# A selective-scan block on one Trainium2 core: decays made two slots ahead, copies of B and C spread over slots, a new order in the opening

## The chip, the cores and the metric

The kernel runs on one core of a Trainium2 chip. The metric is the device time of one execution in microseconds (us). The engines are TensorE (PE; its weight loads are PEld), VectorE (DVE), ScalarE (ACT), GpSimd (POOL) and SyncE (SP), which issues the DMAs.

## The reference

`x` has 8 batches of 1024 positions by 128 channels, f32. Each batch is normalised, scanned in both directions, and multiplied by a gate:

```python
xn = _layernorm(x, axis=-1)
# one direction (the other on the reversed sequence, with weights of its own)
delta, Bm, Cm = split(xn @ x_proj_w.T, [32, 48])          # 32 + 16 + 16
delta  = softplus(delta @ dt_proj_w.T + dt_proj_b)
h[t]   = exp(delta * A) * h[t-1] + delta * Bm * xn        # 128 channels x 16 states
y      = sum over states of h * Cm  + D * xn
g      = silu(three-layer network with weights +1 or -1 of xn)
out    = x + (y_forward + y_backward) * g
```

## The kernel before

**Units and slots.** A batch has 128 channels, 16 states and 2 directions, that is 4096 rows of 1024 positions: 32 units `s` of 128 rows (32 channels by 4 states), 0 to 15 forward and 16 to 31 backward. Each engine has a program of its own over slots `s` (`units`, one per engine). Slots run from 9 (`LEAD`) to 40, so that the end of one batch overlaps the start of the next; `U + n` is slot n of the next batch (`U` is 32). `units` is called for an opening (section `opening`), 7 times for the loop (`looped`) and for the `closing`.

**One unit.** ACT makes the decay exp(delta A) (`decay`, L498). PE copies B to the rows of the unit in the PSUM tile `inner[s % 2]` (`replicate_B`, L742). DVE multiplies it by u, which is delta times x (`input_term`, L650), and scans (`scan`, L663). POOL multiplies the states by C (`times_C`, L408, one slot later). Every fourth slot PE sums four units into `y` (`sum_states`, L752). For 8 units, 5, 7, 13, 15, 21, 23, 29 and 31 (`POOLED`), POOL makes the input term from a copy of B in SBUF (`B_copy`), two to three slots earlier; then no `replicate_B` is needed, and ACT writes the decay into `inner[s % 2]`. Other decays go to a ring `a` of three buffers, so a decay waits for the scan of the third normal unit before it; a pooled one waits for the scan two units before.

**Order on the engines.** Each engine works its list strictly as written. In slot s, ACT before makes the decay of unit s+1, then empties the PSUM banks of the slot's background steps (`evacuate`), then does `silu` (slot 16, with two table loads), `rough_rstd` (12) or `normalise` (14). PE in slot s issues `replicate_B` of unit s+1 (it waits for the scan of unit s-1), `sum_states` where s is 3 modulo 4, and then the background steps, one after the other.

**Background steps** (`shorts` and `nets`) prepare the next batch and feed C to this one, through two PSUM banks `work[0]` and `work[1]`. Before a step PE waits until ACT has emptied the bank's last user (`bank_free`). "turn" transposes x; "delta" is the projection (ACT applies softplus, with a table load before and after); "BC0", "BC1", "BC2" are a chain that splits B and C into three bf16 parts, each made after ACT has emptied the one before; "C" copies C for four units to `C_rep`, "Bcopy" copies B to `B_copy`, each in two halves of 512 columns; "net0", "net1", "net2" are the gate's network; "store" transposes the result, and DVE adds x (`add_residual`, L674). A tuple such as `(20,)` or `(24, 24, 25, 25)` names the slots of a step's parts.

**Opening.** SP loads x, the A tables, biases, skips, scales and network weights. DVE normalises the first batch. The opening uses the same `shorts` list and `first_nets`. SP replicates delta and u over states by DMA (`d_rep`, `u_rep`, 512 KB each).

Of the kernel before, what the change touches and what calls it, by code (L numbers as in the profile page):

```python
# [8 lines left out]
ALU = mybir.AluOpType  # L9
# [3 lines left out]
BANK = 512  # L13
# [12 lines left out]
def build_scan_and_gate(nc, x, x_proj, dt_proj, dt_bias, A_log, D_skip, k0, k1, k2, scales, out):  # L26
# [11 lines left out]
    TILES = L // P  # L38
# [27 lines left out]
    def parts_of_bc(slot, ahead, arg, half, bank):  # L66
        return [(slot, ahead, f"BC{t}", arg, half, bank) for t in range(PARTS)]

# [3 lines left out]
    def weave(*streams):  # L72
        steps = []
        for n in range(max(map(len, streams))):
# [19 lines left out]
    first_nets = ([((20 + m,), 1, "net0", m, 0, 0) for m in range(FM)]  # L94
# [5 lines left out]
    AT = dict(statistics=9, aggregate=11, rough_rstd=12, newton=13, normalise=14, silu=16, u_0=22, u_1=24,  # L100
# [3 lines left out]
    class Section:  # L104
# [3 lines left out]
        def __init__(self, aheads, nets):  # L108
# [12 lines left out]
    opening = Section((1,), first_nets)  # L121
    looped = Section((0, 1), nets)
    closing = Section((0,), nets)
    assert all(a[1:] == b[1:] for a, b in zip(opening.last, looped.last))

    with ExitStack() as ctx:
# [68 lines left out]
        a_loaded = sem("a_loaded")  # L195
        small_loaded = sem("small_loaded")
# [78 lines left out]
        def _(sp):  # L275
# [32 lines left out]
            for d in range(2):  # L308
                for k in range(QUADS):
                    sp.dma_start(a_nat[k * QUADS:(k + 1) * QUADS, d, :].rearrange("g (c s) -> g c s", s=SS),  # L310
                                 A_log[d][:, k * SS:(k + 1) * SS].rearrange("(g c) s -> g c s", c=Q))\
                        .then_inc(a_loaded, 16)
            for d in range(2):
                sp.dma_start(bias_dt[:, d:d + 1], dt_bias[d].rearrange("(p a) -> p a", a=1)).then_inc(small_loaded, 16)
                sp.dma_start(skips[:, d:d + 1], D_skip[d].rearrange("(p a) -> p a", a=1)).then_inc(small_loaded, 16)
# [148 lines left out]
        def _(act):  # L464
# [5 lines left out]
            def finish_constants():  # L470
                act.wait_ge(setup_full, 3)
                act.activation(neg_A[:].rearrange("p d g -> p (d g)"), inner[1][:, BANK:BANK + 2 * GROUPS], ACT.Exp)\
                    .then_inc(neg_A_step, 1)
                act.wait_ge(neg_A_step, 1)
                act.mul(neg_A[:], neg_A[:], -1.0).then_inc(neg_A_step, 1)

                act.mul(s_net[:, 0:1], s_in[:, 0:1], 4.0)
# [23 lines left out]
            def evacuate(b, step, arg, half, bank, use):  # L501
# [7 lines left out]
                elif step == "delta":  # L509
                    for g in range(QUADS):  # L510
                        after(act, d_loaded[arg][g], 16 * b)
                    act.activation(delta[:, arg, cols(half)], src[:], ACT.Softplus, bias=bias_dt[:, arg:arg + 1])\
# [32 lines left out]
            def normalise(b):  # L545

                after(act, rstd_ready, b + 1)
                for j in range(TILES):
                    last = act.activation(x_in[:, j, :], x_in[:, j, :], ACT.Identity, scale=rstd[:, j:j + 1],  # L549
                                          bias=shift[:, j:j + 1])  # L550
                last.then_inc(xn_ready, 1)

            def units(i, sec, first, last, now=True, following=True):
                for s in range(first, last):
                    if (now and s + 1 < UNITS) or (following and s + 1 >= UNITS):
                        decay(*((i, s + 1) if s + 1 < UNITS else (i + 1, s + 1 - UNITS)))
# [7 lines left out]
                    if s == AT["rough_rstd"] and following:  # L564
                        rough_rstd(i + 1)
                        if not now:
                            act.wait_ge(small_loaded, 16 * 7)
                    if s == AT["normalise"] and following and now:
                        normalise(i + 1)
# [8 lines left out]
        def _(dve):  # L578
# [28 lines left out]
            def first_normalise():  # L607

                dve.wait_ge(rstd_ready, 1)
                for j in range(TILES):  # L610
                    last = dve.tensor_scalar(x_in[:, j, :], x_in[:, j, :], rstd[:, j:j + 1], shift[:, j:j + 1],
                                             ALU.mult, ALU.add)
                last.then_inc(xn_ready, 1)

            def take_projections():

                dve.wait_ge(setup_full, 1)
                dve.tensor_copy(dtT[:].rearrange("r d m -> r (d m)"), inner[0][0:R, BANK:BANK + 2 * D])
                for d in range(2):
# [4 lines left out]
                dve.wait_ge(setup_full, 2)  # L624
                dve.tensor_copy(w_delta[:].rearrange("r d m -> r (d m)"), inner[1][:, 0:2 * D])\
                    .then_inc(setup_taken, 1)

            def finish_weights():
# [5 lines left out]
                dve.wait_ge(small_loaded, 16 * 7)  # L634
# [43 lines left out]
            def units(i, sec, first, last, now=True, following=True):  # L678
                for s in range(first, last):
                    if s == AT["aggregate"] and following:  # L680
                        after(dve, stats_ready, i + 2)
                        after(dve, xn_ready, i + 1)
# [28 lines left out]
        def _(pe):  # L711
# [15 lines left out]
            def first_decay_rates():  # L727
# [5 lines left out]
                pe.wait_ge(setup_taken, 2)  # L733
# [91 lines left out]
            def units(i, sec, first, last, now=True, following=True):  # L825
                for s in range(first, last):
# [11 lines left out]
                    for step, t, before, n in sec.parts_in[s]:  # L838
                        _, ahead, what, arg, half, bank = step
                        if not now and t == 0:  # L840
                            if what == "delta" and arg == 0 and half == 0:
                                first_weights()
# [48 lines left out]
```

## Time and profile before

| what | us |
|---|---|
| median of 3 runs | 1033.36 |
| lowest, highest | 1021.92, 1033.38 |
| the profiled execution: its own time | 1028.2 |
| its span, first to last instruction | 1026.4 |

The profile is of one execution. Idle time that the profile puts down to an engine stands in square brackets in the timeline rows, with what ended it. "issue" is idle time that no recorded event explains. PEclk is TensorE's granted clock, 1.0 being 2.4 GHz and 0.5 being 1.2 GHz. An f32 matmul leaves two records.

### The profile page before, as it was taken

What the parts mean: (1) busy time and instruction counts of PE and PEld (TensorE: products, weight loads), DVE (VectorE), ACT (ScalarE), POOL (GpSimd) and SP (SyncE); (2) the same over time, 40 slices, a digit from 0 to 9 for tenths busy, and PEclk for the clock granted to TensorE, in tenths of its full rate; (3) what the DMA queues carried; (4) which work ended last, traced back from release to release, by engine and by line L of the source; (5) the groups of instructions that cost most, each with busy time, mean ns of one, the idle gap of its engine ahead of it and who ended that gap; (6) DMA issues with size and microseconds to landing.
All of it is one profiled execution on the core that took longest, in us unless ns stands there. A gap on an engine that the chain in (4) does not pass through costs nothing.

```text
span 1026.4 us, 8785 instructions
## 1 busy us (share of the span) xinstructions
PE 814.5 (79%) x2730; PEld 272.5 (27%) x2730; DVE 848.4 (83%) x623; ACT 635.1 (62%) x854; POOL 796.0 (78%) x412
## 2 busy tenths in 40 slices
PE   4788788886888779886888878888788877988654
PEld 2223222222223222322232322232222322232211
DVE  4358879897898959988799977989689896998995
ACT  3455876568565676648755586656756567565551
POOL 2256879887897878968898777978879687897885
PEclk9699889999899979999999987999889997999865
DMA  4921346343181452614453332714408144261300
GB/s 77 190 63 17 86 82 129 78 75 84 27 164 42 82 103 37 128 42 102 82 111 89 61 81 50 156 49 82 98 8 161 42 82 82 38 127 47 76 1 20
DMA packets 47406, 80.84 MB, mean 79 GB/s; under 512 B 5504, under 2 KB 30976, under 8 KB 47360
## 3 DMA queue, kind: packets, MB, share of 16 engines
q1 hardware_dynamic: 46912, 80.18, 38.2%
q8 instruction: 22, 0.36, 0.1%
q14 instruction: 24, 0.20, 0.1%
q10 hardware_dynamic: 448, 0.10, 0.0%
HBM read 8.97 MB, written 4.19 MB: 13 GB/s over the span
## 4 chain that ended last, share of the span: by engine, by line
PE 36%; DVE 23%; issue 19%; ACT 15%; POOL 6%; DMA 0%; POOLq 0%; DVEq 0%; ACTq 0%
DVE h L663 12%; PE work L808 10%; DVE inner L650 8%; PE y L752 7%; PE work L803 4%; PE work L782 4%; POOL ch L408 3%; PE inner L742 3%; ACT C_rep L522 3%; PE work L794 2%; POOL bx_sb L420 2%; PE work L784 2%; ACT a L498 2%; ACT x_in L549 2%; ACT h L527 2%
## 5 line engine op out<-in xcount | busy, mean ns | idle before, releaser
L408 POOL TENSOR_TENSOR ch<-h,C_rep 128x1024 f32<-128x1024 f32 x256 | 601.6, 2361 | 198.9 <-DVE h L663 198.9
L663 DVE TENSOR_TENSOR_SCAN h<-a,inner 128x1024 f32<-128x1024 f32 x192 | 439.1, 2287 | 49.0 <-issue 28.4
L650 DVE TENSOR_TENSOR inner<-u_rep,inner 128x1024 f32<-128x1024 f32 x192 | 233.0, 1214 | 65.5 <-PE inner L742 65.0
L808 PE MATMUL work<-h,w 128*128 128x512 f32 x512 | 256.2, 611 | 16.4 <-ACT h L529 12.1
L498 ACT ACTIVATE a<-d_rep,neg_A 128x1024 f32<-128x1024 f32 x192 | 218.0, 1145 | 0.7
L663 DVE TENSOR_TENSOR_SCAN h<-inner,bx_sb 128x1024 f32<-128x1024 f32 x64 | 145.7, 2276 | 33.8 <-ACT inner L498 28.4
L742 PE MATMUL inner<-bc_parts,pick 96*128 96x512 bf16 x384 | 121.5, 400 | 45.2 <-DVE h L663 45.1
L420 POOL TENSOR_TENSOR bx_sb<-u_rep,B_copy 128x1024 f32<-128x1024 f32 x64 | 150.9, 2358 | 0.0
L752 PE MATMUL y<-ch,gather 128*32 128x512 f32 x1024 | 145.0, 690 | 7.3 <-POOL ch L408 7.3
L808 PEld LDWEIGHTS work<-h,w 128*128 128x128 f32 x512 | 94.5, 194 | 109.3 <-issue 61.0
L522 ACT COPY C_rep<-work 128x512 f32<-128x512 f32 x128 | 74.7, 584 | 55.8 <-PE work L794 55.3
L498 ACT ACTIVATE inner<-d_rep,neg_A 128x1024 f32<-128x1024 f32 x64 | 71.4, 1115 | 42.0 <-DVE h L663 42.0
L529 ACT ACTIVATE h<-work,s_net 128x512 f32<-128x512 f32 x64 | 44.0, 687 | 84.3 <-PE work L808 84.3
L794 PE MATMUL work<-bc_parts,pick 96*128 96x512 bf16 x128 | 53.3, 417 | 44.1 <-ACT C_rep L522 32.9
L803 PE MATMUL work<-xnT,w 128*128 128x512 f32 x128 | 79.8, 710 | 8.6 <-ACT h L529 3.2
L519 ACT CAST bc_parts<-work 32x512 bf16<-32x512 f32 x96 | 55.2, 575 | 39.8 <-PE work L784 20.0
L525 ACT COPY B_copy<-work 128x512 f32<-128x512 f32 x64 | 37.3, 583 | 65.2 <-PE work L800 65.2
L742 PEld LDWEIGHTS inner<-bc_parts,pick 96*128 96x128 bf16 x384 | 34.2, 100 | 140.9 <-DVE h L663 84.5
L782 PE MATMUL work<-xnT,w_delta 128*128 128x512 f32 x64 | 45.9, 877 | 25.5 <-ACT xnT L508 24.9
L815 PE MATMUL work<-h,w 128*128 128x512 f32 x128 | 62.3, 598 | 0.6 <-ACT h L527 0.6
L527 ACT ACTIVATE h<-work,s_net 128x512 f32<-128x512 f32 x64 | 44.0, 688 | 28.6 <-PE work L803 28.5
L752 PEld LDWEIGHTS y<-ch,gather 128*32 128x32 f32 x1024 | 29.1, 119 | 88.2 <-issue 78.7
(85 smaller groups left out, 477.2 us busy)
## 6 DMA issues: line engine op xcount, KB each, us to landing
d_rep<-delta SPq DMA_DIRECT2D x64, 512.0 KB, 9.1
u_rep<-u SPq DMA_DIRECT2D x64, 512.0 KB, 7.8
x_in<-in_x SPq DMA_DIRECT2D x8, 512.0 KB, 3.7
x_res<-in_x SPq DMA_DIRECT2D x8, 512.0 KB, 3.6
out<-x_res SPq DMA_DIRECT2D x16, 256.0 KB, 2.3
ch<-in_k SPq DMA_DIRECT2D x1, 256.0 KB, 3.5
a_nat<-in_A_log SPq DMA_DIRECT2D x8, 2.0 KB
ch<-in_k SPq DMA_DIRECT2D x1, 128.0 KB, 3.4
```

Of the source, the lines that this page charges most:

```text
L408: pool.tensor_tensor(ch[:, s % NCG, :], h[:, s % NH, :], C_rep[:, s // QUADS % NC, :], ALU.mult)\
L420: pool.tensor_tensor(bx_sb[:, m % NX, :], u_rep[:, s % QUADS, :], B_copy[:], ALU.mult)\
L498: act.activation(dst, d_rep[:, d * QUADS + k % QUADS, :], ACT.Exp, scale=neg_A[:, d, k:k + 1])\
L522: act.copy(C_rep[:, arg % NC, cols(half)], src[:]).then_inc(C_ready, 1)
L650: dve.tensor_tensor(inner[s % 2][:], u_rep[:, s % QUADS, :], inner[s % 2][:], ALU.mult)\
L663: dve.tensor_tensor_scan(h[:, s % NH, t], decays[:, t], terms[:, t], 0.0, ALU.mult, ALU.add)\
L742: last = pe.matmul(inner[s % 2][:, cols(half)], pick[:, s % GROUPS // QUADS, :], bc_parts[:, d, cols(half)], start=True, stop=True)
L752: last = pe.matmul(y[q * Q:(q + 1) * Q, cols(half)], gather[:], ch[:, (s - QUADS + 1 + q) % NCG, cols(half)], start=False, stop=(s == UNIT ...
L782: last = pe.matmul(dst[:], w_delta[:, arg, :], xnT[:, cols(half)], start=True, stop=True)
L794: last = pe.matmul(dst[:], pick[:, QUADS + arg % QUADS, :], bc_parts[:, d, cols(half)], start=True, stop=True)
L803: last = pe.matmul(dst[:], w0[:, arg * P:(arg + 1) * P], xnT[:, cols(half)], start=True, stop=True)
L808: last = pe.matmul(dst[:], w1[:, t, arg * P:(arg + 1) * P], h1[:, t, :], start=(t == 0), stop=(t == FM - 1))
```

## The change

1. ACT's decays: normal units are made two slots ahead, pooled ones still one slot ahead (`decays_in`). In slots 4, 6, 12, 14, 20, 22, 28 and 30 two decays stand ahead of the slot's evacuations, in slots 3, 5, 11, 13, 19, 21, 27 and 29 none, in the others one.
2. Halves of C and B copies, and the parts of the BC chains, get slots of their own instead of one slot for all.
3. The opening has a list of its own: the BC chain runs in both halves on both banks right after the first delta, then the second delta, C and B copies, then net0 (slots 25 to 28 instead of 20 to 23).
4. `normalise` is done in two pieces, slots 14 and 15, with a signal for each; "turn" waits for its own half.
5. In the opening the bias loads move ahead of the A tables and have a semaphore of their own, ACT's wait for the small loads moves from slot 12 to `finish_constants`, and DVE takes the projections in two pieces around the normalising.

```diff
-    shorts = (pair((10,), 0, "C", 3) + pair((14,), 0, "C", 4) + pair((15,), 0, "Bcopy", 2)
+    def halves(slots, ahead, step, arg):
+        return [((slots[half],), ahead, step, arg, half, 1) for half in range(HALVES)]
+
+    def chain(slots, ahead, arg, half, bank=1):
+        return [((slots[t],), ahead, f"BC{t}", arg, half, bank) for t in range(PARTS)]
+
+    shorts = (halves((10, 11), 0, "C", 3) + halves((14, 15), 0, "C", 4) + halves((16, 16), 0, "Bcopy", 2)
               + pair((17,), 1, "turn", 0, (1, 0)) + pair((18,), 1, "delta", 0, (1, 0))
-              + pair((18,), 1, "delta", 1, (1, 0)) + pair((19,), 0, "C", 5)
-              + parts_of_bc((20,), 1, 0, 0, 1) + parts_of_bc((21,), 1, 0, 1, 1)
-              + pair((22,), 0, "C", 6) + pair((23,), 0, "Bcopy", 3) + pair((26,), 0, "C", 7)
-              + pair((30,), 1, "C", 0) + pair((31,), 1, "Bcopy", 0)
-              + parts_of_bc((U + 1,), 1, 1, 0, 1) + pair((U + 2,), 1, "C", 1) + parts_of_bc((U + 3,), 1, 1, 1, 1)
-              + pair((U + 6,), 0, "store", 0) + pair((U + 6,), 1, "C", 2) + pair((U + 7,), 1, "Bcopy", 1))
+              + pair((18,), 1, "delta", 1, (1, 0)) + halves((19, 20), 0, "C", 5)
+              + chain((20, 21, 21), 1, 0, 0) + chain((22, 22, 23), 1, 0, 1)
+              + halves((23, 24), 0, "C", 6) + halves((24, 25), 0, "Bcopy", 3) + halves((26, 27), 0, "C", 7)
+              + halves((30, 31), 1, "C", 0) + halves((31, U), 1, "Bcopy", 0)
+              + chain((U, U + 1, U + 1), 1, 1, 0) + halves((U + 2, U + 2), 1, "C", 1)
+              + chain((U + 3, U + 3, U + 4), 1, 1, 1) + halves((U + 5, U + 5), 1, "Bcopy", 1)
+              + halves((U + 6, U + 6), 0, "store", 0) + halves((U + 7, U + 8), 1, "C", 2))
+
+    first_shorts = (pair((17,), 1, "turn", 0, (1, 0)) + pair((18,), 1, "delta", 0, (1, 0))
+                    + [((19 + t,), 1, f"BC{t}", 0, half, 1 - half) for t in range(PARTS) for half in range(HALVES)]
+                    + pair((22,), 1, "delta", 1, (1, 0)) + pair((23,), 1, "C", 0, (1, 0))
+                    + pair((24,), 1, "Bcopy", 0, (1, 0))
...
-    first_nets = ([((20 + m,), 1, "net0", m, 0, 0) for m in range(FM)]
+    first_nets = ([((25 + m,), 1, "net0", m, 0, 0) for m in range(FM)]
...
+            def decays_in(s):
+
+                return [s + n for n in (1, 2) if ((s + n) % UNITS in POOLED) == (n == 1)]
...
-                    if (now and s + 1 < UNITS) or (following and s + 1 >= UNITS):
-                        decay(*((i, s + 1) if s + 1 < UNITS else (i + 1, s + 1 - UNITS)))
+                    for r in decays_in(s):
+                        if (now and r < UNITS) or (following and r >= UNITS):
+                            decay(*((i, r) if r < UNITS else (i + 1, r - UNITS)))
...
-                    if s == AT["normalise"] and following and now:
-                        normalise(i + 1)
+                    if s in AT["normalise"] and following and now:
+                        normalise(i + 1, AT["normalise"].index(s))
...
                     if s == AT["aggregate"] and following:
                         aggregate(i + 1)
                         if not now:
+                            take_projections()
                             first_inverse()
                             first_normalise()
-                            take_projections()
+                            take_weights()
                             first_u()
...
-                    if half == 0:
-                        after(pe, xn_ready, b + 1)
+                    after(pe, xn_ready, HALVES * b + half + 1)
```

## Rows read from the trace of the kernel before

**Rows 1.** The page: busy time, and POOL's group of products with C.

```profile
span 1026.4 us, 8785 instructions
...
PE 814.5 (79%) x2730; PEld 272.5 (27%) x2730; DVE 848.4 (83%) x623; ACT 635.1 (62%) x854; POOL 796.0 (78%) x412
...
L408 POOL TENSOR_TENSOR ch<-h,C_rep 128x1024 f32<-128x1024 f32 x256 | 601.6, 2361 | 198.9 <-DVE h L663 198.9
```

**Rows 2.** Stretches: from:to, length, busy us (instructions) by engine, PEclk, DMA share, GB/s.

```profile
656.50:779.30 122.80, 101.04 (x341) 33.85 (x340) 104.79 (x75) 79.43 (x108) 99.51 (x51) 0.92 0.39 81
...
743.00:753.00 10.00, 8.54 (x19) 2.10 (x21) 6.27 (x5) 6.56 (x10) 5.17 (x3) 0.50 0.14 40
```

**Rows 3.** Timeline of DVE, sixth batch: start, us, instruction [idle before <- what ended it].

```profile
689.75 1.23 DVE L650 TENSOR_TENSOR inner<-u_rep,inner 128x1024 f32<-128x1024 f32 x1 [1.67 <-PE inner L742]
...
711.28 2.26 DVE L663 TENSOR_TENSOR_SCAN h<-inner,bx_sb 128x1024 f32<-128x1024 f32 x1
...
715.81 2.29 DVE L663 TENSOR_TENSOR_SCAN h<-a,inner 128x1024 f32<-128x1024 f32 x1 [1.15 <-issue]
...
725.28 2.29 DVE L663 TENSOR_TENSOR_SCAN h<-a,inner 128x1024 f32<-128x1024 f32 x1 [2.57 <-issue]
...
731.84 1.23 DVE L650 TENSOR_TENSOR inner<-u_rep,inner 128x1024 f32<-128x1024 f32 x1 [0.82 <-PE inner L742]
734.65 2.29 DVE L663 TENSOR_TENSOR_SCAN h<-a,inner 128x1024 f32<-128x1024 f32 x1 [1.57 <-ACT a L498]
...
742.12 1.23 DVE L650 TENSOR_TENSOR inner<-u_rep,inner 128x1024 f32<-128x1024 f32 x1 [2.62 <-PE inner L742]
...
749.03 2.29 DVE L663 TENSOR_TENSOR_SCAN h<-inner,bx_sb 128x1024 f32<-128x1024 f32 x1 [3.33 <-ACT inner L498]
...
757.75 2.29 DVE L663 TENSOR_TENSOR_SCAN h<-a,inner 128x1024 f32<-128x1024 f32 x1 [0.42 <-ACT a L498]
```

**Rows 4.** Timeline of ACT, the same batch, slots 14 to 18.

```profile
707.95 1.12 ACT L498 ACTIVATE inner<-d_rep,neg_A 128x1024 f32<-128x1024 f32 x1 [1.30 <-DVE h L663]
...
711.51 3.18 ACT L549 ACTIVATE x_in<-x_in,shift,rstd 128x128 f32<-128x128 f32 x8
...
719.68 0.59 ACT L531 COPY gate<-work 128x512 f32<-128x512 f32 x1 [1.38 <-PE work L815]
...
724.05 1.15 ACT L498 ACTIVATE a<-d_rep,neg_A 128x1024 f32<-128x1024 f32 x1
725.10 1.05 ACT L508 COPY xnT<-work 128x512 f32<-128x512 f32 x2
...
732.11 1.28 ACT L515 ACT_TABLE_LOAD   x1
```

**Rows 5.** Timeline of PE, the same batch.

```profile
684.31 3.12 PE L752 MATMUL y<-ch,gather 128*32 128x512 f32 x16
...
725.81 5.56 PE L782 MATMUL work<-xnT,w_delta 128*128 128x512 f32 x8 [3.56 <-ACT xnT L508]
731.21 0.60 PE L742 MATMUL inner<-bc_parts,pick 96*128 96x512 bf16 x2
...
737.97 1.79 PE L803 MATMUL work<-xnT,w 128*128 128x512 f32 x2
...
754.38 1.02 PE L803 MATMUL work<-xnT,w 128*128 128x512 f32 x2
```

**Rows 6.** Timeline of the opening, all engines.

```profile
18.08 0.69 ACT L512 ACTIVATE delta<-work,bias_dt 128x512 f32<-128x512 f32 x1 [1.02 <-PE work L782]
...
34.14 0.58 ACT L519 CAST bc_parts<-work 32x512 bf16<-32x512 f32 x1 [0.50 <-PE work L788]
...
41.73 2.29 DVE L663 TENSOR_TENSOR_SCAN h<-a,inner 128x1024 f32<-128x1024 f32 x1
...
42.96 5.41 PE L808 MATMUL work<-h,w 128*128 128x512 f32 x8
...
67.86 2.29 DVE L663 TENSOR_TENSOR_SCAN h<-inner,bx_sb 128x1024 f32<-128x1024 f32 x1 [4.10 <-ACT inner L498]
```

More of the change, by code:

```diff
@@ L64, in pair @@
         return [(slot, ahead, step, arg, half, banks[half]) for half in range(HALVES)]
-    def parts_of_bc(slot, ahead, arg, half, bank):
-        return [(slot, ahead, f"BC{t}", arg, half, bank) for t in range(PARTS)]
     def net1(first, slots, ahead, half):
@@ new lines, in build_scan_and_gate @@
+    first_shorts = (pair((17,), 1, "turn", 0, (1, 0)) + pair((18,), 1, "delta", 0, (1, 0))
+                    + [((19 + t,), 1, f"BC{t}", 0, half, 1 - half) for t in range(PARTS) for half in range(HALVES)]
+                    + pair((22,), 1, "delta", 1, (1, 0)) + pair((23,), 1, "C", 0, (1, 0))
+                    + pair((24,), 1, "Bcopy", 0, (1, 0))
+                    + chain((U, U + 1, U + 1), 1, 1, 0) + halves((U + 2, U + 2), 1, "C", 1)
+                    + chain((U + 3, U + 3, U + 4), 1, 1, 1) + halves((U + 5, U + 5), 1, "Bcopy", 1)
+                    + halves((U + 7, U + 8), 1, "C", 2))
@@ L98, in build_scan_and_gate @@
                   + net1(0, [(U + 7, U + 7, U + 8, U + 8)], 1, 1))
-    AT = dict(statistics=9, aggregate=11, rough_rstd=12, newton=13, normalise=14, silu=16, u_0=22, u_1=24,
+    AT = dict(statistics=9, aggregate=11, rough_rstd=12, newton=13, normalise=(14, 15), silu=16, u_0=22, u_1=24,
               gate_y=U + 4, skip_term=U + 5)
@@ L104, in build_scan_and_gate, with __init__ @@
     class Section:
-        def __init__(self, aheads, nets):
+        def __init__(self, aheads, shorts, nets):
             self.parts_in, self.used, self.last = {}, [0, 0], [None, None]
@@ L119, in __init__ @@
                     self.parts_in[slot].append((step, t, before, self.used[bank] - 1))
-    opening = Section((1,), first_nets)
-    looped = Section((0, 1), nets)
-    closing = Section((0,), nets)
+    opening = Section((1,), first_shorts, first_nets)
+    looped = Section((0, 1), shorts, nets)
+    closing = Section((0,), shorts, nets)
     assert all(a[1:] == b[1:] for a, b in zip(opening.last, looped.last))
@@ L195, in build_scan_and_gate @@
         a_loaded = sem("a_loaded")
+        bias_loaded = sem("bias_loaded")
         small_loaded = sem("small_loaded")
@@ L308, in _ @@
             for d in range(2):
+                sp.dma_start(bias_dt[:, d:d + 1], dt_bias[d].rearrange("(p a) -> p a", a=1)).then_inc(bias_loaded, 16)
+            for d in range(2):
                 for k in range(QUADS):
@@ L475, in finish_constants @@
                 act.mul(neg_A[:], neg_A[:], -1.0).then_inc(neg_A_step, 1)
+                act.wait_ge(small_loaded, 16 * 5)
                 act.mul(s_net[:, 0:1], s_in[:, 0:1], 4.0)
@@ L511, in evacuate @@
                         after(act, d_loaded[arg][g], 16 * b)
+                    after(act, bias_loaded, 16 * 2)
                     act.activation(delta[:, arg, cols(half)], src[:], ACT.Softplus, bias=bias_dt[:, arg:arg + 1])\
@@ L543, in rough_rstd, with normalise @@
                 act.activation(rough[:], rough[:], ACT.Exp, scale=-0.5).then_inc(rough_ready, 1)
-            def normalise(b):
+            def normalise(b, half):
                 after(act, rstd_ready, b + 1)
-                for j in range(TILES):
+                for j in range(half * TH, (half + 1) * TH):
                     last = act.activation(x_in[:, j, :], x_in[:, j, :], ACT.Identity, scale=rstd[:, j:j + 1],
@@ L609, in first_normalise, with take_weights @@
                 dve.wait_ge(rstd_ready, 1)
[L610 to L613, printed above, removed]
+                for half in range(HALVES):
+                    for j in range(half * TH, (half + 1) * TH):
+                        last = dve.tensor_scalar(x_in[:, j, :], x_in[:, j, :], rstd[:, j:j + 1], shift[:, j:j + 1],
+                                                 ALU.mult, ALU.add)
+                    last.then_inc(xn_ready, 1)
             def take_projections():
                 dve.wait_ge(setup_full, 1)
-                dve.tensor_copy(dtT[:].rearrange("r d m -> r (d m)"), inner[0][0:R, BANK:BANK + 2 * D])
+                dve.tensor_copy(dtT[:].rearrange("r d m -> r (d m)"), inner[0][0:R, BANK:BANK + 2 * D])\
+                    .then_inc(setup_taken, 1)
+            def take_weights():
+                dve.wait_ge(setup_full, 2)
+                dve.tensor_copy(w_delta[:].rearrange("r d m -> r (d m)"), inner[1][:, 0:2 * D])\
+                    .then_inc(setup_taken, 1)
                 for d in range(2):
@@ L681, in units @@
                         after(dve, stats_ready, i + 2)
-                        after(dve, xn_ready, i + 1)
+                        after(dve, xn_ready, HALVES * (i + 1))
                     if (now and s < UNITS) or (following and s >= UNITS):
@@ L732, in first_decay_rates @@
                 last.then_inc(setup_full, 1)
-                pe.wait_ge(setup_taken, 2)
+                pe.wait_ge(setup_taken, 3)
             def replicate_B(b, s):
@@ L840, in units @@
                         if not now and t == 0:
+                            if what == "turn" and half == 0:
+                                first_weights()
                             if what == "delta" and arg == 0 and half == 0:
-                                first_weights()
                                 pe.wait_ge(setup_taken, 2)
```

8 lines of the change are left out of this document (1 added, 7 removed).

## The prediction

> **What bounds the kernel now.** I read the page first. DVE is busy 83% of the span, PE 79%, POOL 78%, and POOL waited 198.9 us, all of it for DVE's scans [rows 1]. So no engine is saturated over the whole, and the scan on DVE paces the rest. The next view is the table of stretches: one batch, from its scan 0 to that of the next, takes 122.8 us, of which DVE is busy 104.79 and POOL 99.51 [rows 2]. DVE has 18 us of idle in each batch, and that is all that a new order can win, since the change removes no instruction of the loop. The timeline of DVE says where that idle lies, and the pattern repeats in the seven batches that are followed by another: slot 9 (1.67), 16 (1.15), 18 (2.57), 20 (0.82 and 1.57), 22 (2.62), 23 (3.33), 25 (0.42) [rows 3]. Between slots 26 and 8 of the next batch there is next to none. ACT's and PE's timelines then say what each of these waits hangs on.
>
> **Slots 14 to 20: decays two ahead, normalising in two pieces.** Three of the waits are decays that came late on ACT. The decay of 18 runs at 724.05 and the scan at 725.28 [rows 3, 4]; the wait there is marked "issue", but the decay's end (724.05 + 1.15) is the last thing before it. It stood behind the network's last copy (719.68), a table load, silu and another load. The decay of 16 stood behind the whole normalising of 3.18 us, that of 20 behind softplus and its loads [rows 4]. Two slots ahead, all three are made before those blocks. It is tempting to book 1.15 + 2.57 + 0.82 + 1.57 = 6.1 us. That would be wrong, because the next wait is fixed by ACT's total work. From 707.95, which the scan of 13 releases, ACT in the new order has: two decays 2.3, half a C copy 0.6, a relu 0.7, half the normalising 1.6, a decay 1.1, half a copy 0.6, the other half 1.6, a decay 1.1. That is 717.6. Two halves of Bcopy, the second behind PE, end at 719.4; the network's copy ends at 720.1, the block from its end to the next decay (724.05 less 720.27) takes 3.8, a decay 1.1: 725.0. Then come the turn's copies, which start at 725.10 before [rows 4]. So "turn" is not earlier: one more decay stands ahead of it, and ACT's gaps (1.38 and smaller) pay for it. The deltas on PE start when turn's copies end (3.56 us of idle before 725.81), and the B matmuls for unit 20 follow behind them in PE's list, at 731.21, as before [rows 5]. DVE reaches input 20 at about 727.4, since slots 16 to 19 no longer wait, and stands there until 731.8. Four waits become one of 4.4 us, and what is won is the 1.57 of the decay of 20. This holds while PE's order holds; if B came before the deltas, up to 6.1 would be won.
>
> **Slots 20 to 25: the BC chains spread, halves spread.** Softplus's last load ends at 733.4 [rows 4]. I follow the new list twice, with TensorE at 2.4 GHz and at 1.2 GHz, because an f32 matmul takes 1.02 in the one and 1.79 in the other (0.86 and 1.71 back to back) [rows 5]. The full-clock figures come first. After C5's first half (ACT 734.6) slot 20 has decays 21 and 22 ahead of its evacuations: C5's second half leaves its bank at 737.4. BC0 runs to 738.4 or 739.2, B for 22 to 738.9 or 740.3, where input 22 started at 742.12 [rows 3]. In slot 21 the evacuations of BC0, BC1, net0 and BC2 end at 741.8 or 743.8; decay 23 follows, and scan 23 starts at 743.0 or 745.0, against 749.03. In slot 22 decay 24, then BC0 and BC1 of the other half: B for 24 is ready at 745.6 or 749.0. Slot 23's sum, BC2, net0 and C6's first half put B for 25 at 749.6 or 753.8, and scan 25 at 750.8 or 755.0, against 757.75: 6.9 or 2.8. A last 0.5 is lost at input 26, behind Bcopy. So from slot 14 to the batch's end the change wins 6.4 or 2.2 us, the 1.57 included. Before, this stretch ran at a granted clock of 0.50 for ten microseconds [rows 2]. That is the nearest row, so I take 3.5, below the middle: seven times, 24.5 us, with 15 and 45 as ends.
>
> The row shows TensorE at half clock from 743 to 753, busy 8.5 of 10 us but behind gaps [rows 2]. The Trainium skill, TensorE: Matmul & The Clock Gate, section "HAM oscillation — how this bites in real kernels", says that idle gaps between bursts of matmuls throttle the engine again, so that the next burst starts slowly. It speaks against spreading a burst thinly over slots: by it the 2.2 would stand in every batch, 15 us; by a reading of the row alone, where fewer waits mean fewer gaps, nearer 6.4.
>
> What is late after this? POOL has from 737.4 sixteen operations of 2.36 [rows 1] in a row and ends unit 31's product at 775.3; C1 of the next batch needs that at about 778. POOL is close but not the bound.
>
> **Slot 9, halves of C2 moved from slot 6 to 7 and 8.** Input 9 waits 1.67 for B [rows 3]: both halves of C2 and the sum of four units (3.12, mostly at half clock [rows 5]) and both halves of Bcopy stand ahead. In the new list Bcopy is done in slot 5 and only half of C2 precedes B for 9; PE reaches it about when scan 7 ends. Over batches 1 to 7 the wait (1.7 in six, 1.0 in one) sums to 11, and I book it whole. Bcopy now stands ahead of "store" in slots 5 and 6, which costs PE some 0.8 there; scan 5's own wait of about 0.8 goes, and I set the two against each other: 0, between -5 and +5 for the run.
>
> **The closing section** has no BC or delta; its wait at slot 18 (the same as the 2.57) goes, and the decay of 19, now behind silu, takes a part of it: -2, between 0 and -4.
>
> **The opening.** Delta ends at 18.77 and the BC chains, one behind the other on one bank, at 34.72; the first scan starts at 41.73 [rows 6]. Now the turn's copies need not wait for the small loads, and w_delta is made before: delta ends at about 15.4. Two chains on two banks, six evacuations of 0.58 with matmuls between, end at about 20; the second delta, a table load, the constants and four copies bring 26. Net0, four matmuls each behind an evacuation, takes 6.4 at full and 9.8 at half clock. Its evacuations stand ahead of decay 0 in ACT's list, so the first scan comes at 34 or 38: 7.5 or 4 sooner. Net1's sixteen matmuls, which fill PE in slots 0 to 3, can follow at once; before they began at 42.96, behind C and Bcopy [rows 6]. And decay 5, for which scan 5 waited 4.10, stands ahead in its slot [rows 6]. By scan 8 that may be 14. I take 10, between 4 and 14. The bias's earlier load hides nothing that lasts; it costs 0.9 us of SP issue ahead of the A tables, which are wanted some 3 us after they land.
>
> **Sum.** 10 + 11 + 24.5 + 2 = 47.5. Against the profiled execution's own 1028.2 that gives 981 (its span is 1026.4 [rows 1]). The median of the runs shown is 5 above that execution and the lowest 6 below, so I leave 981. Ends: 14 + 11 + 45 + 4 + 5 = 79, which is 949; 4 + 11 + 15 + 0 - 5 = 25, which is 1003.
>
> **Rivals.**
> - The full-clock case: gaps on PE vanish with the waits and the stretch from 736 to 753 runs at 2.4 GHz. 12 + 11 + 45 + 3 = 71: 957. For it: PE's gaps there are mostly ACT's evacuations. Against: two decays stand ahead of them in slots 20 and 22.
> - The section from 14 to 31 gives everything back: the single wait at input 20 and a half clock eat the 3.5. 10 + 11 + 2: 1005.
> - The opening and slot 9 don't do what they say, since net0 ahead of decay 0 holds the first scan and the bank order holds B for 9; only 10 to 15 us remain: about 1016.
> - Slower. Two decays (2.3 us) stand ahead of the evacuations in slots 4, 14, 20, 22 and 30, where before there was one, and PE's next step waits for the bank. If each pushes B of the next unit past DVE by the second decay's 1.14, a batch loses 5.7, seven lose 40, the section's gain is gone, and 40 - 23 leaves the kernel 17 slower: 1045. It decides from 3.3 us a batch, three of the five slots. For it: ACT waits for scans before decays (1.30 at 707.95 [rows 4]), and what stands behind can't pass. Against: in these slots PE has no B to issue, and DVE has a pooled scan first. The Trainium skill, the same page, section "Architectural detail: the array is 16× 32×32, not 1× 128×128", calls ACT strictly first in, first out; the trace shows no evacuation ahead of a waiting decay, and agrees.
>
> **How the numbers follow.** The forecast has 0.55, the full-clock case 0.15, the section given back 0.15, the small gain 0.09, slower 0.06. A difference of 2% is about what a measurement of this kernel can tell from none; from 1028.2 that is below 1007.6 or above 1048.8. The first two cases and most of the third are faster by more: 0.82. The fourth and parts of the third and last lie within: 0.14. Slower by more: 0.04. The range reaches from the best sum to the third case and a little past it: 948 to 1009.
>
> **What would show it.** DVE's idle ahead of scans 16 and 18 gone, and one wait of about 4.4 for B at input 20, with "turn" no earlier against scan 15. Scan 23 no longer waiting 3.3 for its decay. No wait at input 9. The first scan between 34 and 38. A batch of about 118 instead of 122.8. It is wrong if input 20 does not wait (then I lost gain), if PE's waits for banks in slots 20 to 24 grow past DVE's, or if the first scan stays near 41.

## The result, and the profile of the changed kernel

The changed kernel takes 983.18 us, the median of four runs (982.8 to 985.5); the kernel before, run beside it, 1029.49 (1021.92 to 1033.38). The ratio is 0.956, with a 95% interval of 0.950 to 0.963: 4.4% faster, and 2 us above the forecast. Its profiled execution took 985.5, 42.7 less than that of before. The page of the changed kernel:

```profile
span 983.5 us, 8823 instructions
...
PE 798.0 (81%) x2730; PEld 270.8 (28%) x2730; DVE 846.7 (86%) x623; ACT 631.2 (64%) x854; POOL 793.6 (81%) x412
...
L422 POOL TENSOR_TENSOR ch<-h,C_rep 128x1024 f32<-128x1024 f32 x256 | 599.8, 2360 | 157.5 <-DVE h L686 100.7
```

DVE and POOL are busy as long as before [rows 1], so the 42.9 us of span are idle time that went. POOL waits 41 less, and part of its waiting is new. In the changed kernel's view of the waits (us in total, times, longest) it now waits for C:

```profile
POOL ch L422 <- DVE h L686: 100.7, 74, 17.3
...
POOL ch L422 <- ACT C_rep L538: 56.8, 18, 5.8
```

**Where the time went.** From the starts of DVE's scans (scan n belongs to unit n) the span divides like this:

| stretch | won, us | forecast |
|---|---|---|
| start to scan 10 of the first batch | 2.5 | 10 |
| scans 8 to 10, batches two to eight (input 9) | 12.0 | 11 |
| scan 15 to the batch's end, seven batches | 22.5 | 24.5 |
| scan 15 to the end, last batch | 4.3 | 2 |
| all else (scans 0 to 8, batches two to eight) | 1.5 | 0 |
| sum, before rounding | 42.9 | 47.5 |

The third line is not one number. The stretch from scan 20 to scan 26 in the changed kernel, by batch, one to four and six (from:to, length, busy us by engine with instructions in brackets, granted clock, DMA share, GB/s):

```profile
125.98:150.43 24.45, 20.79 (x61) 6.15 (x54) 18.64 (x11) 16.97 (x24) 16.82 (x8) 0.79 0.45 86
243.22:264.69 21.47, 16.51 (x61) 5.30 (x54) 18.65 (x11) 16.85 (x24) 16.81 (x8) 1.00 0.51 98
358.30:382.75 24.45, 20.80 (x61) 6.27 (x54) 18.64 (x10) 16.97 (x24) 16.83 (x8) 0.79 0.49 86
475.51:498.70 23.19, 19.30 (x61) 5.91 (x54) 18.64 (x10) 16.97 (x24) 16.79 (x8) 0.85 0.48 91
...
707.50:728.97 21.47, 16.51 (x61) 5.29 (x54) 18.64 (x11) 16.86 (x24) 16.81 (x8) 1.00 0.51 98
```

The same list of instructions takes 21.47 at a granted clock of 1.00 (two batches), 23.2 at 0.85 (two) and 24.45 at 0.79 (three). DVE's own work in it is 18.64. Before, the stretch was not one number either: it took 22.84 to 26.56 at clocks of 0.93 to 0.74. The kernel before, fourth and sixth batch:

```profile
492.78:515.62 22.84, 18.38 (x57) 5.68 (x57) 18.44 (x11) 16.46 (x24) 18.69 (x9) 0.93 0.42 86
...
734.65:761.19 26.54, 22.45 (x57) 6.72 (x57) 18.54 (x10) 16.38 (x24) 18.57 (x9) 0.74 0.35 73
```

The timeline of DVE in the sixth batch of the changed kernel (start, us, instruction, idle before and what ended it):

```profile
706.23 1.23 DVE L673 TENSOR_TENSOR inner<-u_rep,inner 128x1024 f32<-128x1024 f32 x1 [4.05 <-PE inner L766]
...
710.10 2.29 DVE L686 TENSOR_TENSOR_SCAN h<-inner,bx_sb 128x1024 f32<-128x1024 f32 x1 [0.32 <-ACT inner L513]
...
713.17 1.23 DVE L673 TENSOR_TENSOR inner<-u_rep,inner 128x1024 f32<-128x1024 f32 x1 [0.78 <-PE inner L766]
...
717.26 2.29 DVE L686 TENSOR_TENSOR_SCAN h<-inner,bx_sb 128x1024 f32<-128x1024 f32 x1 [0.54 <-ACT inner L513]
```

Four waits ahead of scan 20 [rows 3] have become one of 4.05, at input 20. Inputs and scans 21 to 23, which waited up to 3.33, wait 0.3 to 0.8 in this batch, which ran at full clock; in the third, at 0.79, input 22 waits 2.12 and scan 23 waits 1.43. ACT and PE in the same stretch show what still sets this pace. ACT:

```profile
706.50 1.28 ACT L531 ACT_TABLE_LOAD   x1
708.41 0.59 ACT L538 COPY C_rep<-work 128x512 f32<-128x512 f32 x1 [0.62 <-PE work L817]
708.89 1.12 ACT L513 ACTIVATE inner<-d_rep,neg_A 128x1024 f32<-128x1024 f32 x1
709.94 1.14 ACT L513 ACTIVATE a<-d_rep,neg_A 128x1024 f32<-128x1024 f32 x1
710.98 0.57 ACT L538 COPY C_rep<-work 128x512 f32<-128x512 f32 x1
...
716.07 1.10 ACT L513 ACTIVATE inner<-d_rep,neg_A 128x1024 f32<-128x1024 f32 x1
717.20 1.15 ACT L513 ACTIVATE a<-d_rep,neg_A 128x1024 f32<-128x1024 f32 x1
718.38 0.57 ACT L535 CAST bc_parts<-work 32x512 bf16<-32x512 f32 x1
```

PE:

```profile
711.60 1.10 PE L807 MATMUL work<-xnT,w_bc 128*96 128x512 f32 x2 [1.30 <-ACT C_rep L538]
...
719.00 0.41 PE L811 MATMUL work<-bc_parts,neg 32*96 32x512 bf16 x1 [0.83 <-ACT bc_parts L535]
```

The decays of units 21 and 22 run from 708.89, those of 23 and 24 from 716.07. Behind each pair stands an evacuation of `work[1]`, and PE's next step stands still for it, 1.30 and 0.83 us.

### The profile page after: what moved, and what is told of

Its sections match the earlier page's. It is cut to its first block, busy times and chain, and to the rows that moved or that the text cites. A ratio compares the mean times of both kernels' runs of the same rounds, so it can differ in the third digit from the quotient of the medians.

```text
span 983.5 us, 8823 instructions
## 1 busy us (share of the span) xinstructions
PE 798.0 (81%) x2730; PEld 270.8 (28%) x2730; DVE 846.7 (86%) x623; ACT 631.2 (64%) x854; POOL 793.6 (81%) x412
## 4 chain that ended last, share of the span: by engine, by line
PE 46%; ACT 19%; issue 17%; DVE 14%; POOL 1%; POOLq 0%; ACTq 0%; DVEq 0%
PE work L831 12%; PE y L776 9%; DVE inner L673 6%; DVE h L686 6%; ACT a L513 6%; PE work L826 5%; PE work L805 4%; PE work L807 4%; PE inner L766 4%; PE work L838 4%; ACT bc_parts L535 2%; ACT inner L513 2%; ACT h L543 2%; ACT C_rep L538 2%; ACT h L545 2%
## 5 line engine op out<-in xcount | busy, mean ns | idle before, releaser
L831 PE MATMUL work<-h,w 128*128 128x512 f32 x512 | 247.9, 602 | 13.9 <-ACT h L545 11.4
L776 PE MATMUL y<-ch,gather 128*32 128x512 f32 x1024 | 134.4, 646 | 8.6 <-POOL ch L422 8.6
L826 PE MATMUL work<-xnT,w 128*128 128x512 f32 x128 | 82.0, 727 | 7.3 <-ACT h L543 5.2
L838 PE MATMUL work<-h,w 128*128 128x512 f32 x128 | 63.3, 598 | 0.8 <-ACT h L543 0.8
L817 PE MATMUL work<-bc_parts,pick 96*128 96x512 bf16 x128 | 50.1, 391 | 17.1 <-ACT C_rep L538 14.1
L807 PE MATMUL work<-xnT,w_bc 128*96 128x512 f32 x64 | 42.9, 761 | 17.9 <-ACT C_rep L538 9.1
```

The costliest lines, as they stand in the source:

```text
L776: last = pe.matmul(y[q * Q:(q + 1) * Q, cols(half)], gather[:], ch[:, (s - QUADS + 1 + q) % NCG, cols(half)], start=False, stop=(s == UNIT ...
L826: last = pe.matmul(dst[:], w0[:, arg * P:(arg + 1) * P], xnT[:, cols(half)], start=True, stop=True)
L831: last = pe.matmul(dst[:], w1[:, t, arg * P:(arg + 1) * P], h1[:, t, :], start=(t == 0), stop=(t == FM - 1))
L838: last = pe.matmul(dst[:], w2[:, t, :], h2[:, t, :], start=(t == 0), stop=(t == FM - 1))
```

## The experiments

All ratios are to the kernel before on the same chip, with the 95% interval; short diffs are against the changed kernel unless said otherwise. The medians of the kernel before lie between 1025.7 and 1029.7 on the chips used, and its single runs between 1020.7 and 1034.9, so a few us between two experiments are not told apart by their times alone.

### The decays alone, and without them

**e1** puts only the new `decays_in` into the kernel before.

```diff
...
-                    if (now and s + 1 < UNITS) or (following and s + 1 >= UNITS):
-                        decay(*((i, s + 1) if s + 1 < UNITS else (i + 1, s + 1 - UNITS)))
+                    for r in decays_in(s):
+                        if (now and r < UNITS) or (following and r >= UNITS):
+                            decay(*((i, r) if r < UNITS else (i + 1, r - UNITS)))
```

> The kernel before with the decays two slots ahead and nothing else. Chain theory: ACT's work from the scan of 13 to softplus is one chain, so the four waits at slots 16 to 20 become one of about 4 us at input 20, and a batch wins about 1.6 us; with 7 batches and the closing one's slot 18, 11 to 20 us below the kernel before: a ratio to before of 0.980 to 0.990. Rival, each wait is worth its own length: 1.15 + 2.57 + 0.82 + 1.57 = 6.1 us a batch, some 45 us: a ratio of about 0.956, as much as the whole change.

Measured: 1062.31 us, ratio 1.034 (1.027 to 1.042). Slower, by 35 us, where both the expectation and its rival had a gain. The four waits at slots 16 to 20 do become one at input 20 (5.11 in the sixth batch), but a new one stands ahead of it, for B of unit 17. DVE, sixth batch:

```profile
750.00 1.23 DVE L655 TENSOR_TENSOR inner<-u_rep,inner 128x1024 f32<-128x1024 f32 x1 [3.24 <-PE inner L747]
```

Scans 15 to 20 take 25.8 on average against 23.5 before, and scans 20 to 26 take 27.9 against 25.2.

**e2** makes every decay one slot ahead again.

```diff
-                return [s + n for n in (1, 2) if ((s + n) % UNITS in POOLED) == (n == 1)]
+                return [s + 1]
```

> The changed kernel with all decays one slot ahead again. Chain theory: 11 to 20 us above the changed kernel's 983, that is 994 to 1003, with the wait at input 20 split again into waits at 16, 18 and 20. Rival, each wait is worth its own length: about 45 us, 1028.

Measured: 962.95 us, ratio 0.939 (0.931 to 0.947). The changed kernel loses 20 us by its first part; the expectation and its rival both had the sign wrong. The stretch of scans 20 to 26 in e2, batches one and six:

```profile
124.05:142.63 18.58, 15.65 (x52) 5.20 (x53) 18.05 (x10) 15.35 (x22) 16.82 (x8) 1.00 0.51 104
...
688.47:707.04 18.57, 15.65 (x52) 5.21 (x53) 18.04 (x10) 15.35 (x22) 17.48 (x8) 1.00 0.51 104
```

All seven batches take 18.57 or 18.58 at a clock of 1.00; DVE has half a us of idle left. ACT in the sixth, at the same place as above:

```profile
685.94 1.28 ACT L531 ACT_TABLE_LOAD   x1
687.23 1.15 ACT L513 ACTIVATE a<-d_rep,neg_A 128x1024 f32<-128x1024 f32 x1
688.29 0.57 ACT L538 COPY C_rep<-work 128x512 f32<-128x512 f32 x1
688.75 1.12 ACT L513 ACTIVATE inner<-d_rep,neg_A 128x1024 f32<-128x1024 f32 x1
689.80 0.58 ACT L538 COPY C_rep<-work 128x512 f32<-128x512 f32 x1
...
695.03 1.11 ACT L513 ACTIVATE inner<-d_rep,neg_A 128x1024 f32<-128x1024 f32 x1
696.31 0.58 ACT L535 CAST bc_parts<-work 32x512 bf16<-32x512 f32 x1 [0.17 <-PE work L807]
```

Between the table load and the cast there is one decay fewer ahead of each copy: the second C copy starts 3.86 after the load (4.48 in the changed kernel), the cast 10.4 after it (11.9). PE's steps behind these two evacuations wait 0.28 and not at all, where they waited 1.30 and 0.83:

```profile
690.44 1.10 PE L807 MATMUL work<-xnT,w_bc 128*96 128x512 f32 x2 [0.28 <-ACT C_rep L538]
...
697.06 0.41 PE L811 MATMUL work<-bc_parts,neg 32*96 32x512 bf16 x1
```

What e2 pays is in DVE's timeline:

```profile
679.24 2.29 DVE L686 TENSOR_TENSOR_SCAN h<-a,inner 128x1024 f32<-128x1024 f32 x1 [3.27 <-issue]
...
688.47 2.29 DVE L686 TENSOR_TENSOR_SCAN h<-a,inner 128x1024 f32<-128x1024 f32 x1 [1.57 <-ACT a L513]
```

Scan 18 waits 3.27 and scan 20 1.57 for decays behind silu and softplus. Scans 15 to 20 take 23.1 on average, against 21.7 with the early decays. So early decays win 1.4 a batch ahead of scan 20 and lose 4.7 behind it (23.24 on average against 18.58).

**e5** keeps two slots ahead for units 16 to 20 alone, so that no slot from 20 on has two decays.

```diff
-                return [s + n for n in (1, 2) if ((s + n) % UNITS in POOLED) == (n == 1)]
+                return [r for r in (s + 1, s + 2) if r - s == (2 if UNITS // 2 <= r % UNITS <= UNITS // 2 + 4 else 1)]
```

> The changed kernel with only the decays of units 16 to 20 two slots ahead, all others one. Queue theory: what costs is the second decay ahead of the evacuations of the C copy and the BC chain in slots 20 and 22, and the half clock that PE's longer gaps bring; what the early decays of 16 to 20 win stays, at most the 1.15 of the decay of 20 in each of 7 batches. So 953 to 963, at or below the kernel with all decays one ahead (963), and the stretch from scan 22 to 26 back to 13.0 us. Rival, early decays as such are bad (ACT waits for scans ahead of evacuations anywhere): near the changed kernel's 983.

Measured: 958.06 us, ratio 0.930 (0.926 to 0.934). Scans 15 to 20 take 21.5 on average (21.7 in the changed kernel); 20 to 26 in the second batch:

```profile
238.43:258.11 19.68, 16.52 (x61) 5.30 (x54) 18.27 (x10) 15.83 (x23) 16.48 (x8) 1.00 0.55 107
```

The cost sits in the other units' early decays. Six of the seven batches run this stretch at 1.00, and scans 22 to 26 take 13.6 in them, where 13.0 was expected and the changed kernel takes 14.5 to 16.3.

### The opening, the spread and the normalising

**e3** gives the opening the loop's list and net0 its old slots, 20 to 23.

```diff
...
-    opening = Section((1,), first_shorts, first_nets)
+    opening = Section((1,), shorts, first_nets)
```

> The changed kernel with the opening's steps in the loop's order (net0 at slots 20 to 23, BC chains one after the other on one bank, the second delta before them). The prediction booked 10 us for the opening: by it 993. From the two traces the opening is 2.2 us at the first scan and nothing more up to scan 8: by that 985 to 986.

Measured: 986.01 us, ratio 0.960 (0.953 to 0.967). That is 3 us above the changed kernel, less than the two intervals can tell apart. The first scan starts even earlier without the new order (36.65 against 39.49), but scans 0 to 4 then take 21.4 instead of 17.7, and scan 10 starts 0.9 later (89.24 against 88.36): by the traces the order of the opening is worth about 1 us.

**e4** puts halves and chains back into one slot each (the old `shorts`), and keeps the rest.

```diff
-               + chain((20, 21, 21), 1, 0, 0) + chain((22, 22, 23), 1, 0, 1)
-               + halves((23, 24), 0, "C", 6) + halves((24, 25), 0, "Bcopy", 3) + halves((26, 27), 0, "C", 7)
+               + parts_of_bc((20,), 1, 0, 0, 1) + parts_of_bc((21,), 1, 0, 1, 1)
+               + pair((22,), 0, "C", 6) + pair((23,), 0, "Bcopy", 3) + pair((26,), 0, "C", 7)
...
```

> The changed kernel with the copies of C and B and the parts of the BC chains in one slot each, as before, in the loop. If the spreading is what removes the wait at input 9 (11 us) and shortens slots 20 to 25 (about 10 us): 1000 to 1006, with input 9 waiting 1.7 us again. Rival, the decays alone do it: 983 to 988.

Measured: 1031.11 us, ratio 1.003 (0.999 to 1.007): no gain is left, and the loss of 48 us is far beyond the expectation and its rival. Scans 20 to 26 take 27.4 on average against 23.2, three times the loss that was expected there. Input 9 waits its 1.7 again in only two of the seven batches: scans 0 to 8 ahead of it take 30.2 instead of 29.1, so that most of the wait has moved. **e11** does the same to the chains alone.

```diff
-               + chain((20, 21, 21), 1, 0, 0) + chain((22, 22, 23), 1, 0, 1)
+               + chain((20, 20, 20), 1, 0, 0) + chain((21, 21, 21), 1, 0, 1)
...
-               + chain((U, U + 1, U + 1), 1, 1, 0) + halves((U + 2, U + 2), 1, "C", 1)
-               + chain((U + 3, U + 3, U + 4), 1, 1, 1) + halves((U + 5, U + 5), 1, "Bcopy", 1)
+               + chain((U + 1, U + 1, U + 1), 1, 1, 0) + halves((U + 2, U + 2), 1, "C", 1)
+               + chain((U + 3, U + 3, U + 3), 1, 1, 1) + halves((U + 5, U + 5), 1, "Bcopy", 1)
```

> The changed kernel with each BC chain's three parts in one slot again (20, 21, 1 and 3 of the next batch), the halves of C and B copies still spread. If the chains in one slot hold PE ahead of B for 22, 24 and 2, most of what the spreading undone cost (48 us) comes back: 1010 to 1030, with scan 23 waiting 3.3 as before. Rival, the halves of the copies carry it: 985 to 1000.

Measured: 1020.73 us, ratio 0.995 (0.992 to 0.998). Of the 48 us of the spread, 37.5 are lost with the BC chains alone. The stretch of scans 20 to 26 in e11, fourth batch:

```profile
494.14:522.05 27.91, 23.26 (x61) 6.36 (x54) 18.52 (x10) 16.94 (x24) 16.83 (x8) 0.69 0.39 76
```

DVE there waits for B of unit 22 and the decay of 23:

```profile
503.74 1.23 DVE L673 TENSOR_TENSOR inner<-u_rep,inner 128x1024 f32<-128x1024 f32 x1 [4.71 <-PE inner L766]
...
510.88 2.29 DVE L686 TENSOR_TENSOR_SCAN h<-inner,bx_sb 128x1024 f32<-128x1024 f32 x1 [3.59 <-ACT inner L513]
```

These are the two places at which the kernel before waited (2.62 and 3.33 in its sixth batch [rows 3]). The changed kernel waits 0.78 and 1.41 there in its fourth batch.

**e10** normalises in one piece, in slot 14.

```diff
-                    if s in AT["normalise"] and following and now:
-                        normalise(i + 1, AT["normalise"].index(s))
+                    if s == 14 and following and now:
+                        normalise(i + 1, 0)
+                        normalise(i + 1, 1)
```

> The changed kernel with both halves of the normalising in slot 14. With the decays of 16 and 17 made early, ACT's chain up to the turn is as long either way: 983 to 986. Rival, the second piece's evacuation ahead of it matters (C4's second half in slot 15 and the decay of 17): 988 to 996.

Measured: 980.18 us, ratio 0.955 (0.952 to 0.958). On top of the spread the two pieces win nothing that can be measured. On the old list it is otherwise: e4 has early decays and two pieces, e1 early decays and one piece, and e4 is 31 us faster. Input 17, which waits 3.24 in e1, waits 0.55 in e4, and scans 15 to 20 take 22.0 on average instead of 25.8. The two also differ in the opening, where e4's first scan starts 4.5 us sooner; no run splits the two causes further.

### What else was late

**e7** tests the forecast's side claim that B ahead of the deltas would win up to 6.1 a batch: the deltas move to slot 19.

```diff
-               + pair((17,), 1, "turn", 0, (1, 0)) + pair((18,), 1, "delta", 0, (1, 0))
-               + pair((18,), 1, "delta", 1, (1, 0)) + halves((19, 20), 0, "C", 5)
+               + pair((17,), 1, "turn", 0, (1, 0)) + pair((19,), 1, "delta", 0, (1, 0))
+               + pair((19,), 1, "delta", 1, (1, 0)) + halves((19, 20), 0, "C", 5)
```

> The changed kernel with the deltas in slot 19, so that B for 20 stands ahead of them on PE. The prediction's claim: input 20 no longer waits its 4.0 to 5.0, and up to that is won: 955. Queue theory: the pooled decay of 21 stands behind softplus and its loads on ACT, so the wait moves from input 20 to scan 21 and little is won: 978 to 988.

Measured: 1003.67 us, ratio 0.973 (0.967 to 0.980), 20 us above the changed kernel. Input 20 waits no more (scans 15 to 20 take 17.2), but scan 21 does, for a pooled decay that stands on ACT behind softplus and its table loads. DVE and ACT in the fifth batch:

```profile
599.62 0.69 ACT L528 ACTIVATE delta<-work,bias_dt 128x512 f32<-128x512 f32 x1 [2.18 <-PE work L805]
...
603.09 1.28 ACT L531 ACT_TABLE_LOAD   x1
...
604.87 1.12 ACT L513 ACTIVATE inner<-d_rep,neg_A 128x1024 f32<-128x1024 f32 x1
...
606.08 2.29 DVE L686 TENSOR_TENSOR_SCAN h<-inner,bx_sb 128x1024 f32<-128x1024 f32 x1 [5.90 <-ACT inner L513]
```

The stretch of scans 20 to 26 of that batch takes 30.83, at a clock of 0.76:

```profile
597.89:628.72 30.83, 25.72 (x65) 7.89 (x62) 18.64 (x11) 20.69 (x28) 20.48 (x10) 0.76 0.36 70
```

**e6** takes e2 (decays one slot ahead) and moves silu, with its two table loads, from slot 16 to 26.

```diff
-    AT = dict(statistics=9, aggregate=11, rough_rstd=12, newton=13, normalise=(14, 15), silu=16, u_0=22, u_1=24,
+    AT = dict(statistics=9, aggregate=11, rough_rstd=12, newton=13, normalise=(14, 15), silu=26, u_0=22, u_1=24,
```

> All decays one ahead, and silu with its two table loads in slot 26 instead of 16. Chain theory: silu's 3.7 us stand in ACT's chain ahead of the turn's copies, and the wait of 3.3 at scan 18 is that block; out of the chain, scan 18 and input 20 don't wait, 4 us a batch and 2.6 in the closing one: 930 to 938. Rival, the chain is bound elsewhere (softplus's loads, the deltas on PE): 955 to 963.

Measured: 934.18 us, ratio 0.907 (0.904 to 0.911). Scans 15 to 20 take 18.9 instead of e2's 23.1, and 26 to 32 19.1 instead of 18.6. The one larger wait left ahead of scan 21 is that of scan 20:

```profile
666.45 2.29 DVE L686 TENSOR_TENSOR_SCAN h<-a,inner 128x1024 f32<-128x1024 f32 x1 [1.57 <-ACT a L513]
```

**e8** lets net0 in the opening use both PSUM banks.

```diff
-    first_nets = ([((25 + m,), 1, "net0", m, 0, 0) for m in range(FM)]
+    first_nets = ([((25 + m,), 1, "net0", m, 0, m % 2) for m in range(FM)]
```

> The changed kernel with the opening's four net0 steps on the two banks in turn, so that a matmul needn't wait for the evacuation of the one before. If bank and half clock hold the first scan (net0 took 11.3 us there), it takes 6 to 7, the first scan starts at about 35 and the run ends 4 us sooner: 979. Rival, PE bounds slots 0 to 7 whatever the first scan does: 982 to 984 with the first scan earlier all the same.

Measured: 977.60 us, ratio 0.951 (0.945 to 0.956). The interval overlaps that of the changed kernel, but in the traces the first scan starts at 35.80 instead of 39.49, and scan 10 at 83.02 instead of 88.36.

**e9** joins e6 and e8 and makes the decays of 20 and 28 two slots ahead, to take away those two waits; **e12** is the same with every decay one slot ahead.

```diff
...
-                return [s + n for n in (1, 2) if ((s + n) % UNITS in POOLED) == (n == 1)]
+                return [r for r in (s + 1, s + 2) if r - s == (2 if r in (20, 28) else 1)]
```

> One slot ahead with silu in slot 26 and the opening's net0 on two banks, and two slots ahead only for the decays of 20 and 28, which stood behind softplus's loads (wait 1.6 at scan 20) and behind silu (1.0 at scan 28). Queue theory: 2.6 us in each of 7 batches and 5 in the opening below the 934 of silu in slot 26: 911 to 922. Rival, the decay of 20 ahead of the deltas only moves the wait to input 20 and into the chain: 925 to 930.

> All decays one slot ahead, silu in slot 26, the opening's net0 on two banks: the two gains lie in different stretches (slots 16 to 20 of the loop, and the opening) and should add. 934 less the 4 to 6 that two banks gave: 928 to 930, a ratio to before of about 0.903. Rival, the early decay of 20 was not what kept the combined kernel at 936, and two banks cost in the loop what they win in the opening: 934 to 937.

Measured: e9 936.53 us, ratio 0.913 (0.909 to 0.916); e12 927.96, ratio 0.902 (0.899 to 0.905). The two early decays cost 9 us more than they save: in e9 scan 20's wait becomes waits at input 20 (1.08 in the sixth batch) and input 24 (1.19) for B. e12 beats both kernels, the changed one by 55 us. Its page:

```profile
span 925.9 us, 8823 instructions
...
PE 754.0 (81%) x2730; PEld 260.5 (28%) x2730; DVE 841.9 (91%) x623; ACT 629.0 (68%) x854; POOL 793.3 (86%) x412
```

DVE is busy 91% of the span, and no more than 84 us of idle are left in it.

## Why the forecast held, and which steps failed

The time was right, and so was most of the mechanism. That the sum came so near is partly luck: the opening won 7.5 us less than was booked, and the closing section, slot 9 and scans 0 to 8 together won 4.8 more.

- **Slots 14 to 20: right.** Scans 16 and 18 wait no more, one wait at input 20 is left (4.0 to 5.0; 4.4 was said), and "turn" starts 13.4 after scan 15, where it was 13.8. 1.57 a batch was booked, and the stretch from scan 15 to 20 won 1.8.
- **Slots 20 to 25: right in total, partly by luck.** From scan 15 to its end, a batch won 0.5, 4.7, 2.0, 1.1, 4.8, 6.6 and 2.9, together 22.5 us: 3.2 a batch, where 3.5 was booked. The forecast read the sixth batch of the kernel before and took its waits for those of all seven. But scan 23's wait of 3.33 was 1.97 in three of them and 2.80 in a fourth, so there was less to win there. Where the start was the same, the two reckonings held: the sixth batch won 6.6 at a clock of 1.00 from scan 20 to 26 (6.4 was reckoned for full clock), the seventh 2.9 at 0.79 (2.2 for half clock).
- **Slot 9: right.** Its wait is gone in all seven batches, 12.0 for 11. Slots 5 to 7, set at 0, gave 0.
- **The opening: mis-sized, 10 booked and 2.5 measured.** The first scan starts at 39.49, outside the 34 to 38 that was stated. Delta (15.6), the BC chain (19.8) and the copies (26.5) end within half a us of what was said, but net0 took 11.3 where 6.4 to 9.8 stood. The timeline of the opening, all engines:

```profile
29.49 2.08 PE L826 MATMUL work<-xnT,w 128*128 128x512 f32 x2 [0.78 <-ACT h L543]
...
37.31 0.69 ACT L543 ACTIVATE h<-work,s_net 128x512 f32<-128x512 f32 x1 [2.17 <-PE work L826]
...
37.89 3.21 ACT L513 ACTIVATE a<-d_rep,neg_A 128x1024 f32<-128x1024 f32 x3
...
39.49 2.29 DVE L686 TENSOR_TENSOR_SCAN h<-a,inner 128x1024 f32<-128x1024 f32 x1
...
62.96 2.29 DVE L686 TENSOR_TENSOR_SCAN h<-inner,bx_sb 128x1024 f32<-128x1024 f32 x1 [3.49 <-ACT inner L513]
```

  One round of net0 is a matmul of 2.08, not 1.79, and a relu on one bank; the granted clock was 0.50 from 27 to 38. e8, with a second bank, brings the first scan to 35.80. "Net1 can follow at once" brought nothing, since it fills PE in slots 0 to 3 as before, and scan 5 still waits 3.49 for a decay that was to stand ahead.
- **The closing section: 4.3 instead of 2.** It lies outside the ends that were given (0 to 4), to the good side.
- **The step that hid the most: the decays were never priced by themselves.** The list was followed with two decays ahead of slot 20's and 22's evacuations, and that gave the right totals; but the working for slots 14 to 20 credits them, and no term says that the list without them would be better. e2 says so by 20 us, e1 by 35. The "slower" rival had the mechanism: "two decays stand ahead of the evacuations", priced at 40 for the run. In the changed kernel it is there at half that price, covered by the spread, which wins 48. By PE's rows the forecast's reason against it ("PE has no B to issue") was beside the point: PE stood still over the chain's next step.
- **"If B came before the deltas, up to 6.1 would be won": false.** In e7 the wait moves past scan 20 to scan 21 and grows to 5.90.
- **"POOL is close but not the bound": right, but not why it waits.** It waits 56.8 us for C copies, and none before. The halves are not the main cause: e2 has them too and waits 9.9 for C, and e4, with early decays and without halves, waits 22.5. The long wait comes with both together.

**What the 20 us are made of.** From scan 15 to 26 the seven batches take 23 us more in the changed kernel than in e2. At a clock of 1.00 from scan 20 to 26 a batch is slower than e2's by 1.2 to 1.5 (42.8 against 41.6 and 41.4 in the second and sixth), which makes some 10 of the 23. The other 13 or so go with TensorE's clock, 0.79 or 0.85 in five of seven batches where e2 has 1.00 in all: 24.45 against 21.47 for the same instructions. In the third batch the granted clock is 0.51 from 362.4, where PE's stop of 1.31 ends, to 372.8, and 1.00 behind it. That the longer stops of PE behind the second decay bring the clock down is argued from these pairs, not shown by a run that changes the stops alone. The Trainium skill, TensorE: Matmul & The Clock Gate, section "HAM oscillation — how this bites in real kernels", says that gaps between bursts of matmuls throttle the engine; its example has waits for DMA that are longer than the stops of 1.30 and 0.83 here. The traces agree only in part: e11 and e7, whose waits are longer, have 0.69 and 0.76 in the batches shown above, but e1, whose stretch of 27.9 us is as long as e11's, has 0.82 in all seven batches. They don't give a rule for one batch either, since one and the same list ran at 0.79 and at 1.00.

**Open.** The spread was not run alone on the kernel before; the nearest is e2, which holds every part but the decays and is 64 us faster than the kernel before. It was not tried why e3's earlier first scan doesn't last, beyond scans 0 to 4 being slower.

## What to carry to other kernels

On an engine that works strictly in order, work done ahead of its need is not free: ask what stands behind it and who waits for that. Here decays ahead of time saved DVE 1.4 us a batch and cost 4.7: PSUM banks were emptied later, PE stood still longer, and its clock was lower in most batches. When a change has several parts, price each against the list without it, too: the sum was right, and one of its parts cost 20 us. The price of a part depends on the others, as that of the normalising in two pieces did. Read more than one batch before multiplying by seven. Spread dependent chains on an in-order engine over slots, and move blocks with table loads to where less depends on what stands behind them: silu in slot 26 won 4.2 us a batch ahead of scan 20 and cost 0.5 behind scan 26.

## What was not expected of the hardware

One list of instructions in the same kernel ran at granted clocks of 0.79, 0.85 and 1.00 in different batches, 24.45 to 21.47 us, while e2 and e6, with shorter stops of PE, had 1.00 in every one of the seven. The forecast had put one rate for all seven. The kernel before already showed the spread: 22.84 to 26.56 us at 0.93 to 0.74.

An f32 matmul of two records took 2.08 in the opening at half clock, longer than the 1.79 that the forecast took for it [rows 5]. The row of 1.79 lies only partly at half clock: from 737.9 to 739.8 the granted clock was 0.58. At 743.37, inside the ten microseconds at 0.50 [rows 2], the kernel before took 1.91, and the changed kernel's third batch took 2.08 at 365.80.
